# Tile 30's second half gets x from VectorE, and b2's product moves between the condition's layers

### Which function is being tuned?

```python
h = gelu(embedding @ W0 + b0); h = gelu(h @ W1 + b1)
att = softmax(h @ W2 + b2)
agg_w = einsum('bk,koi->boi', att, weight); agg_b = att @ bias_k
y = einsum('boi,bih->boh', agg_w, x) + agg_b[:, :, None]
result = einsum('bsd,od->bso', y, W_base) + b_base
ax = einsum('bsd,rd->bsr', y, A_w)
probs = softmax(einsum('bsd,ed->bse', y, router_w))
mixed = einsum('bseq,bse->bsq', einsum('bsr,erq->bseq', ax, cores), probs)
out = x + result + 2.0 * einsum('bsr,or->bso', mixed, B_w)
```

### What was edited?

The second half of tile 30 no longer gets x by the product with the identity and a copy on ScalarE; VectorE adds x in a final half of its own, between those of (30, 0) and (31, 0). Tile 30's store waits for that half. The logits of the condition move from `pz` to PSUM bank 2 (`clog`). b2's one-row product opens the accumulation there, between the first and the second layer, and one of four warming transposes is dropped at that place. The transposes into bank 2 (`transposes_w(2)`) get a wait on the exponential that reads the logits.

```diff
--- before.py
+++ after.py
@@ -11,7 +11,7 @@
 
 P = 128
 
-WARM = {"first": 2, "start": 4, "condT": 3, "h1": 4, "h2": 1}
+WARM = {"first": 2, "start": 4, "condT": 3, "h1": 3, "h2": 1}
 
 
 def adaln_ffn(nc, x, cond, W0, b0, W1, b1, W2, b2, weight, bias_k, W_base, b_base, A_w, B_w,
@@ -159,6 +159,7 @@
 
         w_banks = [banks[:, b] for b in (0, 1, 2, 1)]
         arT = banks[:, R1, 0:DC * SM]
+        clog = banks[:, 2, 0:KC]
         kwrep_ps = banks[:, R1, 0:KO]
         attcol_ps = banks[:, R1, 0:TILES * KC]
         bwT = banks[0:2 * R, 3]
@@ -191,7 +192,7 @@
 
 
 
-        halves = ((26, 0), (27, 0), (26, 1), (27, 1), (28, 1), (29, 0), (30, 0), (31, 0))
+        halves = ((26, 0), (27, 0), (26, 1), (27, 1), (28, 1), (29, 0), (30, 0), (30, 1), (31, 0))
         added = ((28, 0), (29, 1))
         HALVED = halves[0][0]
 
@@ -323,7 +324,7 @@
                     sp.dma_start(out_t[t][:, 0:OH], out_sb[:, t % OBUFS, 0:OH]).then_inc(stored[t % OBUFS], 16)
                 else:
                     if t == LATE:
-                        sp.wait_ge(final_act_ok, 1)
+                        sp.wait_ge(final_half_ok, half_no(30, 1))
                     sp.dma_start(out_t[t], out_sb[:, t % OBUFS, :]).then_inc(stored[t % OBUFS], 16)
                 if t + XBUFS < TILES:
                     load_x(t + XBUFS)
@@ -544,7 +545,7 @@
                 else:
                     pe.wait_ge(u_l_ok, {27: u_no(30, 0), 29: u_no(30, 1), 31: u_no(31, 1)}[t])
                 mix(t, 1, r1_bank(t))
-                if t >= LATE:
+                if t == LAST:
                     pe.wait_ge(ld_x[t % XBUFS], 16 * (t // XBUFS + 1))
                     pe.matmul(banks[:, r1_bank(t), 0:OH], ident[:], x_sb[:, t % XBUFS, OH:O],
                               start=False, stop=False, skip_group_check=True)
@@ -609,6 +610,9 @@
             pe.wait_ge(condT_ok, 1)
             pe.matmul(pz[:, P:2 * P], W0_sb[:], condT[:], start=True, stop=True).then_inc(h1_ps, 1)
             keep_busy(WARM["h1"])
+            pe.wait_ge(ld_b2, 16)
+            pe.wait_ge(ones_set, 1)
+            pe.matmul(clog, ones_row[:], b2_row[:], start=True, stop=False, skip_group_check=True)
             pe.wait_ge(ld_w1, 16)
             pe.wait_ge(h1_ok, 1)
             pe.matmul(pz[:, 0:P], W1_sb[:], h1T[:], start=True, stop=True).then_inc(h2_ps, 1)
@@ -622,12 +626,9 @@
             transposes_w(1)
             transposes_x(0)
             pe.wait_ge(ld_w2, 16)
-            pe.wait_ge(ld_b2, 16)
-            pe.wait_ge(ones_set, 1)
             pe.wait_ge(h2_ok, 1)
             pe.wait_ge(wsum_a_ok, 1)
-            pe.matmul(pz[:, P:P + KC], h2T[:], W2_sb[:], start=True, stop=False)
-            pe.matmul(pz[:, P:P + KC], ones_row[:], b2_row[:], start=False, stop=True)
+            pe.matmul(clog, h2T[:], W2_sb[:], start=False, stop=True, skip_group_check=True)
             pe.matmul(wsum_bc, wsum_a[:].to_broadcast([SM, P]), ident[0:SM, 0:SM],
                       start=True, stop=True).then_inc(clog_ps, 1)
             pe.wait_ge(kw4_ok, 1)
@@ -637,6 +638,7 @@
             last.then_inc(kwrep_ps_ok, 1)
             transposes_x(1)
             product(0, 0)
+            pe.wait_ge(cexp_ok, 1)
             transposes_w(2)
             pe.wait_ge(sel_ok, 1)
             pe.wait_ge(kwrep_ok, 1)
@@ -770,7 +772,7 @@
                                ACT.Copy).then_inc(half_copied, 1)
 
             def final_second(t):
-                act.wait_ge(tail_ps, t + 2 if t == LAST else t + 1)
+                act.wait_ge(tail_ps, t + 2)
                 act.wait_ge(stored[t % OBUFS], 16 * (t // OBUFS))
                 act.activation(out_sb[:, t % OBUFS, OH:O], banks[:, r1_bank(t), 0:OH],
                                ACT.Copy).then_inc(final_act_ok, 1)
@@ -794,7 +796,7 @@
             high_w(1)
             high_x(0)
             act.wait_ge(cnmax_ok, 1)
-            act.activation(cexp[:], pz[:, P:P + KC], ACT.Exp, bias=cnmax[:, 0:1],
+            act.activation(cexp[:], clog, ACT.Exp, bias=cnmax[:, 0:1],
                            accum_out=csum[:, 0:1]).then_inc(cexp_ok, 1)
             high_x(1)
             high_u(0, 0)
@@ -862,9 +864,8 @@
             copy_half(28, 0)
             high_mT(15)
             copy_half(29, 1)
-            final_second(LATE)
             final_second(LAST)
-            act.wait_ge(final_act_ok, 2)
+            act.wait_ge(final_act_ok, 1)
             act.dma_start(out_t[LAST][:, OH:O], out_sb[:, LAST % OBUFS, OH:O]).then_inc(stored[LAST % OBUFS], 16)
 
         @block.vector
@@ -982,7 +983,7 @@
             low_w(1)
             low_x(0)
             dve.wait_ge(clog_ps, 1)
-            dve.tensor_reduce(cnmax[:], pz[:, P:P + KC], AX_X, ALU.max, negate=True).then_inc(cnmax_ok, 1)
+            dve.tensor_reduce(cnmax[:], clog, AX_X, ALU.max, negate=True).then_inc(cnmax_ok, 1)
             dve.wait_ge(kwrep_ps_ok, 1)
             dve.tensor_copy(kwrep[:].rearrange("p k o -> p (k o)"), kwrep_ps).then_inc(kwrep_ok, 1)
             dve.wait_ge(cexp_ok, 1)
@@ -1069,6 +1070,7 @@
             low_mT(15)
             final_half(29, 0)
             final_half(30, 0)
+            final_half(30, 1)
             final_half(31, 0)
```

### Where does the old version spend its time?

The page is one execution under the profiler, slowest core; times in us unless marked ns, Lnnn a source line. Parts: engine busy times, 40 slices in busy tenths (PEclk is TensorE's granted clock), DMA queues, the critical chain, the costliest instruction groups (busy, mean ns, idle before and its releaser), DMA issues.

```text
span 151.9 us, 3635 instructions
## 1 busy us (share of the span) xinstructions
PE 147.5 (97%) x1161; PEld 144.9 (95%) x1161; DVE 132.2 (87%) x274; ACT 77.8 (51%) x237; POOL 118.5 (78%) x164
## 2 busy tenths in 40 slices
PE   7999999999999999999999999999999999999992
PEld 6899999899999999999999999999999999999981
DVE  4389979999999997999999999999999999877872
ACT  2567677554546272644446462726444464624441
POOL 7864787989898989898787879797887878796030
PEclk9999999999999999999999999999999999999999
DMA  3999943189999996858393927666343525030306
GB/s 73 272 280 185 192 77 141 52 262 199 240 268 235 304 236 222 214 172 243 108 274 110 254 91 227 192 203 217 138 138 107 173 73 188 19 139 4 138 30 246
DMA packets 27552, 26.34 MB, mean 173 GB/s; under 512 B 2756, under 2 KB 18884, under 8 KB 27534
## 3 DMA queue, kind: packets, MB, share of 16 engines
q1 hardware_dynamic: 26764, 25.87, 63.1%
q0 software_dynamic: 192, 0.11, 0.4%
q10 hardware_dynamic: 578, 0.14, 0.4%
HBM read 17.67 MB, written 8.39 MB: 171 GB/s over the span
## 4 chain that ended last, share of the span: by engine, by line
PE 92%; DVE 4%; issue 1%; ACT 1%; DVEq 0%; ACTq 0%
PE banks L507 59%; PE banks L518 15%; PE banks L575 5%; PE pz L556 2%; PE banks L584 2%; PE pz L564 2%; DVE z L917 2%; PE banks L589 1%; PE pz L565 1%; PE banks L602 1%; DVE u_l L873 1%; PE banks L596 1%; PE banks L549 1%; DVE tail_w L1029 0%; PE pz L610 0%
## 5 line engine op out<-in xcount | busy, mean ns | idle before, releaser
L507 PE MATMUL banks<-WT_h,xT_h 128*128 128x280 f32 (+1 forms) x256 | 75.1, 293 | 0.2 <-DVE u_l L873 0.2
L507 PE MATMUL banks<-WT_l,xT_h 128*128 128x280 f32 (+1 forms) x256 | 73.2, 286 | 0.0
L507 PE MATMUL banks<-WT_h,xT_l 128*128 128x280 f32 (+1 forms) x256 | 73.1, 286 | 0.0
L730 ACT ACTIVATE u_h<-banks 128x280 fp32r<-128x280 f32 (+1 forms) x64 | 25.2, 393 | 47.0 <-PE banks L507 46.7
L507 PEld LDWEIGHTS banks<-WT_h,xT_h 128*128 128x128 f32 x256 | 48.1, 188 | 0.5 <-DVE u_l L873 0.3
L507 PEld LDWEIGHTS banks<-WT_l,xT_h 128*128 128x128 f32 x256 | 48.2, 188 | 0.0
L507 PEld LDWEIGHTS banks<-WT_h,xT_l 128*128 128x128 f32 x256 | 48.1, 188 | 0.0
L339 POOL TENSOR_TENSOR xT_l<-xT,xT_h 128x512 fp32r<-128x512 f32 x29 | 37.7, 1299 | 2.6 <-ACT xT_h L724 0.4
L882 DVE STREAM_TRANSPOSE xT<-x_re 128x512 f32<-128x512 f32 x30 | 33.2, 1106 | 0.3 <-issue 0.3
L873 DVE TENSOR_TENSOR u_l<-banks,u_h 128x280 fp32r<-128x280 f32 (+1 forms) x64 | 27.5, 430 | 5.8 <-ACT u_h L730 5.2
L917 DVE SCALAR_TENSOR_TENSOR z<-small,rinv,eprob 128x128 f32<-128x128 f32 x32 | 25.1, 824 | 1.6
(11 more groups left out here) (131 smaller groups left out, 204.5 us busy)
## 6 DMA issues: line engine op xcount, KB each, us to landing
x_sb<-in_x_dram SPq DMA_DIRECT2D x32, 256.0 KB, 3.5
out_dram<-out_sb SPq DMA_DIRECT2D x31, 256.0 KB, 2.3
x_re<-in_x_dram SPq DMA_DIRECT2D x60, 128.0 KB, 5.2
Wb_sb<-in_L_ffn_W_base_dram SPq DMA_DIRECT2D x4, 256.0 KB, 4.1
W_sb<-in_L_cond_W_dram SPq DMA_DIRECT2D x2, 64.0 KB, 2.5
out_dram<-out_sb ACTq DMA_DIRECT2D x1, 128.0 KB, 1.9
out_dram<-out_sb SPq DMA_DIRECT2D x1, 128.0 KB, 2.0
cond_sb<-in_cond_dram SPq DMA_DIRECT2D x1, 64.0 KB, 2.2
```

Of the source, the lines that this page charges most:

```text
L507: last = pe.matmul(u_ps_of(t, h), a[:, t % TBUFS, c, :], w[:, c, h, 0:COLS[h]], start=(c == 0 and n == 0), stop=(c == DC - 1 and n == 2))
L730: act.activation(u_h[:, t % UBUFS, h, 0:COLS[h]], u_ps_of(t, h), ACT.Copy).then_inc(u_h_ok, 1)
```

### How long did it take before?

| | before |
|---|---|
| median of 3 runs | 154.01 us (153.72 to 154.39) |
| the profiled execution, its time | 153.74 us |
| its span in the profile | 151.9 us |
| TensorE busy | 147.5 us (97%) |
| VectorE busy | 132.2 us (87%) |
| ScalarE busy | 77.8 us (51%) |
| GpSimd busy | 118.5 us (78%) |
| granted TensorE clock | 9 of 9 tenths in all 40 slices |

### What happened to the run time?

Change in run time: +0.46%.

Over 17 executions each, the changed kernel has a median of 155.16 us (153.61 to 156.86) and the kernel before 153.84 us (153.56 to 154.4). The ratio is 1.0046, with a 95% interval of 1.0025 to 1.0067; it is taken from the executions less than 1.5% above the fastest of their kernel and leaves out three of the changed kernel's. Between the two medians it is 1.0086. The number can't be understood without the spread: the changed kernel's executions lie in groups, seven at 153.6 to 154.3 us, seven at 155.1 to 155.3 and three at 156.7 to 156.9. The kernel before has one group only. A single trace shows one execution, and the trace after is that of the fastest (153.61 us).

The account below looks back on a forecast made before the run. The prediction took TensorE (97% busy) to bound the kernel, with a second gate at both changed places. Terms of -0.08, -0.02 and +0.12 us summed to about 0, giving 153.95 us, range 153.5 to 154.45.

Parts of the forecast that it names:

- The step that failed: Ahead of the second layer: b2's product replaces one warming transpose, and nothing is expected from that.
- a second gate: Prelude: tile 0's first product also waits for VectorE's xT_l half, so at most 0.06 to 0.1 of 0.29 us comes through.
- The new wait of the third weight transposes on the exponential: Prelude: the wait on the condition's exponential is over before it is asked for.
- the identity's product stood in a wait: End: tile 30's tail product still waits for VectorE's low part, so removing the identity's product gains 0 to 0.05 us.
- VectorE's extra half: End: the new half of 0.42 us fits in the 0.47 us that VectorE idled ahead of the last half.
- tile 30's store: End: it leaves some 0.4 us later, overlaps tile 31's store and pushes the end by 0.1 to 0.15 us.
- The sum about 0: Whole kernel: the prelude's -0.08, the identity product's -0.02 and the later store's +0.12 us add to about 0.
- three terms: Prelude product's move -0.08 us, identity product's removal at the end -0.02, tile 30's later store +0.12.
- The alternative that was named: TensorE's order binds in prelude and end: about 0.6 us gained, 153.4 us; faster by over 0.5% had chance 0.08.
- a slower kernel: Whole kernel: the outcome slower, outside the within-0.5% band, had chance 0.06.

Follow-up runs that it names:

- The prelude's part alone: Kernel before with b2's product between the layers, bank 2 for the logits, three warming transposes instead of four, tile 30 unchanged: median 155.31 us, ratio 0.9995.
- Tile 30's part alone: Kernel before with VectorE adding x in a final half for tile 30's second half, prelude unchanged: median 154.05 us, ratio 1.0007.

### Why was the prediction wrong?

- **Main cause.** The one-row, 8-column product of b2 between the condition's first two layers puts about half of the executions into slower groups. Of 25 executions of the changed kernel 13 took 155.1 to 157.8 us and 12 took 153.6 to 154.3. The prelude's part alone gave 6 of 12 at 156.7 us or more (median 155.31 us). A product of that form which needs no load, put into the kernel before in place of one warming transpose, gave 155.1, 157.0, 157.9 and 158.4 us in four of twelve at a recorded mean clock of 0.996 to 1.000; of 85 executions of the kernel before, none above 154.4 us has such a clock. Tile 30's part alone, the dropped transpose alone and a wait for b2's row alone gave none above 154.5 us in twelve each.
- **The step that failed** is the sentence that b2's product takes the place of one warming transpose ahead of the second layer and that nothing was expected from that. It priced the product by its slot on TensorE and put that at nothing. The slot is indeed not where microseconds go: the second layer's loads begin at 5.01 and 5.53 us in two traces of the changed kernel and at 5.33 before. Measured, the term is 0 in about half of the executions and 1.4 to 4.1 us in the others. What the forecast didn't look at is that TensorE's clock is still low in this stretch: in the trace before, the loads of the warming transposes stand 0.22 us apart until about 6 us. The clock is the likely way to the loss, but that is not shown, see below.
- **What a disturbed clock costs.** With the warming transposes between the layers taken out of the changed kernel, one profiled execution had its granted clock at 0.50 from 8 to 14 us and took 156.44 us, 2.8 us more than the same kernel's fastest. The changed kernel's slower executions lose 1.4, 3.1 and 4.1 us over its 153.7, the order of such a stretch.
- **What stays open.** No slower execution of the changed kernel was traced. Their recorded mean clock is 0.996 to 1.000, and the fall of 6.8 us seen in the other kernel left 0.978, so such a fall is not what happened there. A first rise that comes later would fit, because the column doesn't record the low level at the start. The traces at hand bear on it: in the four of kernels without such a product ahead of the second layer the clock rose between 6 and about 7 us (from the base weights' first transposes to the next product it is 0.83 to 1.07 us), and in all seven of kernels with it at 4 to 5.2 us (0.68 us in each). The product can't have brought the rise forward, for in all seven its own loads already took the 0.29 us that they take at the high level (at 8.69 us in the trace before). But all of these traces except one are of executions at 153.6 to 154.3 us, so early risers are what would be left if the executions whose clock is still low at the product were the ones that turn slow. That is argued, not shown, and a loss of time elsewhere than in the clock is not ruled out. Nor is it shown why an 8-column product does harm and an idle 0.34 us in its place does not, or whether a one-row product of more columns would: none was run.
- **In the prelude:** right that a second gate stands beside TensorE where b2's product leaves, and still mis-sized, since the gate holds it all. The forecast let 0.06 to 0.1 us of the product's 0.29 come through, and nothing did: from the transposes of tile 0's x to tile 0's first load it is 2.08 us with the product and 2.08 without it, and TensorE idles 0.21 us instead. In ten traces the first load follows the start of VectorE's low part of x by 0.52 to 0.53 us. That the first load came at 9.70 to 9.82 us in two traces of the changed kernel, against 9.96 before, is an earlier rise of the clock and not this term. The new wait of the third weight transposes on the exponential costs nothing, as forecast: the exponential is done at 10.38 us, and these transposes begin at 11.37.
- **Right, at the end:** that the identity's product stood in a wait. Without it the tail's weights still go 0.11 us after VectorE's low part, and TensorE idles 0.60 us ahead of them where it idled 0.36. VectorE's extra half fits: the idle time ahead of the last half went from 0.47 to 0.15 us. And tile 30's store, 0.38 us later against the last half, runs into tile 31's without a dip between them and costs about 0.1 us (from the start of the last half to the end of the span 3.08 to 3.10 us in six traces, 2.97 to 3.00 in five without it), at the lower edge of the forecast 0.1 to 0.15.
- **The sum about 0** holds for the undisturbed executions: the fastest took 153.61 us, and before 153.56. Its three terms, forecast as -0.08, -0.02 and +0.12 us, measured 0, 0 and +0.1. That the trace after is no longer than the one before in spite of this is the clock's earlier rise, 0.22 us that stand in none of the terms. The range of 153.5 to 154.45 us holds just these executions. The median, 155.16 us, is outside it because half of the executions are not of that kind. The alternative that was named, a gain down to 153.4 us, was on the wrong side, and a slower kernel was given a chance of 0.06 without a mechanism that would make it so.

### What carries over to other kernels?

Where a kernel spends its first microseconds at TensorE's low clock, a product's slot need not be its whole price. Here an 8-column product in that stretch, in place of one warming transpose, made half of the executions 1.4 to 4.1 us slower. Read the spacing of equal transposes to see where the clock rises, and time a change ahead of that point by many executions, since one trace may show the kind that it doesn't hurt. In this kernel the one-row product did no harm behind the rise, at 8.69 us. Work that stands ahead of a wait which something else ends (here the identity's product ahead of VectorE's low part) is worth nothing when it goes, however long its chain looks; b2's product ahead of VectorE's low part of x was the same case.

### What did the runs show that was not expected?

- The granted clock of the records reads 1.00 in the first microseconds, though transposes there stand 0.22 us apart and after the rise 0.12 us. So a mean clock of 1.000 doesn't show that an execution rose in time, and executions of 157.8 and 158.1 us have it.
- The clock can fall again within a busy stretch. It fell at about 7.7 us in the kernel without warming transposes between the layers, with TensorE busy 2.44 of the 3 us before 7 us, and came back only at about 14.6 us, though TensorE was busy for all 6 us between 8 and 14. The Trainium skill, "TensorE: Matmul & The Clock Gate", section "HAM oscillation — how this bites in real kernels", tells of a fall after waits for DMA of some 3 to 5 us. This trace doesn't agree: from TensorE's first load to the fall its loads never stood still for longer than 0.45 us (a wait for DMA), with 0.36 us of another wait before it.
- 139.0 us between the first tile's first load and the last half are the same to 0.02 us in both kernels, so the time between them is not where these two executions differ.
